# A chunk's one-hot kept in PSUM instead of SBUF, in a graph network kernel

## The chip, the cores and the metric

One core of a Trainium2 chip runs the whole program. The time is the device's own, in microseconds (us), from launch to end; lower is better. Its engines are TensorE (PE; weight loads PEld), VectorE (DVE), ScalarE (ACT), GpSimd (POOL) and SyncE (SP, which only issues DMAs here). SBUF is the working memory, PSUM the eight banks that TensorE writes into.

## What is computed

Two graph layers over 6250 nodes of 160 features (64 scalars, 32 vectors) and 200000 edges sorted by destination. Each layer gathers the source node's row of every edge, combines it with the edge's four harmonics y (y0 scalar, y1 vector) and sums over the edges of a destination. Layer 0 also weighs every edge with a small network on 8 radial numbers. Cut to what matters:

```
h = silu(edge_scalars @ fcW1 / sqrt(8));  w = h @ fcW2 / sqrt(64)      # layer 0: 192 weights an edge
xs, xv = f_s[edge_src], f_v[edge_src]                                   # the gather
outA = wA * xs * y0;            outD = wD * einsum('eud,ed->eu', xv, y1) / sqrt(3)
outB = wB * xs * y1;            outC = wC * xv * y0
agg = segment_sum(concat([outA, outD, outB, outC]), edge_dst)           # the sum over edges
x = layernorm(x + cos * sc + sin * (agg @ W2))                          # layer 0
m = segment_sum(products of x[src] with e0, e1 and W1..W5, dst)         # layer 1, no edge weights
x = layernorm(x + x + relu(m @ W))
```

The weights commute with the sum, so the kernel first sums over edges the products of the row and each of the 4 harmonics, and maps the sums of each node afterwards.

## The kernel before

After `load_and_embed`, `sum_over_edges` runs once for each layer, with `close_layer_0` in between. A chunk is 7 tiles of 128 edges, so a layer has 224 chunks, and four chunks make one turn of the loops (`RING` = 4). As the edges are sorted by destination, a chunk's destinations nearly always lie in one window of 32 nodes. The engines work on a chunk like this:

- POOL (L481) gathers 7 x 128 rows by indirect DMA into one of 4 ring slots. It may reuse a slot when `w_used` (layer 0) or `chunk_summed` (layer 1) says so. Its program is a straight list of 1563 gathers for a layer.
- PE, layer 0 only: L559 makes the hidden layer, ACT applies silu (L699), and L573 makes the edge weights into the four banks `w_banks`, in two groups: banks 0 and 1, then 2 and 3. Each group waits for `w_used`, which says how many banks of the chunk before VectorE has read.
- VectorE in `weigh`, layer 0 only: `product` = weights (PSUM) times gathered rows (SBUF), 4 times L753 and 7 times L758, with one count of `w_used` for each bank. Then in `make_spread`: L769 compares each edge's destination with the window's 32 nodes, which gives the one-hot `chosen` (7 x 32 numbers a partition), and L773 multiplies it with the edge's 4 harmonics, giving `spread` (7 x 128 numbers).
- PE: L588 sums over the edges of the chunk, `window` = spread^T times product (layer 0) or times gathered rows (layer 1), 7 matrix products of f32, each traced as two.
- SP (L532) loads the window's 128 rows of the running total from HBM into the only `slab`; VectorE adds `window` to it (L790 and L793 in layer 0, L787 in layer 1); SP stores it (L534). The next load waits until this store has landed. PE's next window waits for the add.
- Every four chunks: in layer 0 VectorE splits radial data in three (L97 to L105), behind the add of every fourth chunk; PE and ACT map one tile of finished nodes.

VectorE's order for chunk c is `weigh(c + 1)`, `first_spread(c + 1)`, then the add of chunk c. PE's is the weights of c + 1, the hidden layer of c + 2, the window of c. `chosen` has two places in SBUF by turns. If a chunk has edges beyond its window, a loop repeats spread, window and add with the next 32 nodes (`base`); 225 passes are made in each layer.

Of the kernel before, what the change touches and what calls it, by code (L numbers as in the profile page):

```python
# [21 lines left out]
ALU = mybir.AluOpType  # L22
# [6 lines left out]
P = 128  # L29
# [3 lines left out]
NY = 4  # L33
# [3 lines left out]
CH = 7  # L37
# [6 lines left out]
WIN = P // NY  # L44
# [286 lines left out]
def sum_over_edges(nc, io, keep, layer, result=None):  # L331

    weighted = layer == 0
# [3 lines left out]
    with ExitStack() as ctx:  # L337
        def sb(name, shape, dt=F32):
            return ctx.enter_context(nc.sbuf_tensor(f"{name}{layer}", shape, dt))

        def sem(name):
            return ctx.enter_context(nc.semaphore(f"{name}{layer}"))

        def psum(name, shape):
            return ctx.enter_context(nc.psum_tensor(f"{name}{layer}", shape, F32))

        gathered = sb("gathered", [P, RING, CH, D])
        spread = sb("spread", [P, 2, CH, P])
        chosen = sb("chosen", [P, 2, CH, WIN])
        base = sb("base", [P, 1])  # L350
        slab = sb("slab", [P, D])
        sums = sb("sums", [P, ROW])
# [8 lines left out]
        if weighted:  # L361
            product = sb("product", [P, 2, CH, PROD])
            radial = sb("radial", [2 * K_HALF, 2, SPAN], BF16)
            raw = sb("raw", [P, SUB])
            rest = sb("rest", [P, SUB])
            parts = sb("parts", [P, 3, SUB], BF16)
            hidden = sb("hidden", [2 * HID, SPAN])
            hid_bank = psum("hid_bank", [2 * HID, 512])
            w_banks = psum("w_banks", [P, 4, 512])

        rows_in = [sem(f"rows_in_slot{q}_") for q in range(RING)]
        radial_in = [sem("radial_in_even"), sem("radial_in_odd")]
# [3 lines left out]
        w_used = sem("w_used")  # L376
        chunk_summed = sem("chunk_summed")
        spread_ready = sem("spread_ready")
        more_spread = sem("more_spread")
# [28 lines left out]
        NB = len(banks_of)  # L408
# [145 lines left out]
        def _(pe):  # L554
# [23 lines left out]
            passes = pe.alloc_register(f"pe_passes{layer}")  # L578
            extra = pe.alloc_register(f"pe_extra{layer}")
# [3 lines left out]
            def sum_window(h, n, made, count):  # L583

                pe.wait_ge(window_added, n + 1)
                pe.wait_ge(made, count + 1)
                for k in range(CH):
                    mm = pe.matmul(window[:, 0:width], spread[:, h % 2, k, :],  # L588
                                   product[:, h % 2, k, :] if weighted else gathered[:, h, k, :],
                                   start=(k == 0), stop=(k == CH - 1))  # L590
                mm.then_inc(window_ready, 1)
                pe.reg_add(passes, passes, 1)

            def sum_windows(c, i, h):
                if not weighted:
                    pe.wait_ge(rows_in[h], rows_landed(c, i, h))
                sum_window(h, pe.snap(passes), spread_ready, c)
                lo, hi = bounds(pe, c)
                with pe.If(hi - lo >= WIN):
                    with pe.Fori(lo + WIN, hi + 1, WIN):  # L600
                        sum_window(h, pe.snap(passes), more_spread, pe.snap(extra))
                        pe.reg_add(extra, extra, 1)

            def turn_node(tile):
# [136 lines left out]
        def _(dve):  # L741
            passes = dve.alloc_register(f"dve_passes{layer}")
            dve.reg_mov(passes, 0)

            def weigh(c, i, h):

                slot, half = h % RING, h % 2
                dve.wait_ge(rows_in[slot], rows_landed(c, i, h))
                for b, tiles in enumerate(banks_of):
                    m, pair = len(tiles), slice(tiles[0], tiles[-1] + 1)  # L750
                    dve.wait_ge(w_ready, c * NB + b + 1)
                    w = w_banks[:, b, 0:m * WNUM].rearrange("p (t w) -> p t w", t=m)
                    nc.vector.tensor_tensor(  # L753
                        product[:, half, pair, :].rearrange("p t (a f) -> p t a f", a=2)[:, :, :, 0:MUL0],
                        w[:, :, 0:2 * MUL0].rearrange("p t (a f) -> p t a f", a=2),
                        gathered[:, slot, pair, 0:MUL0].unsqueeze(2).broadcast_to([P, m, 2, MUL0]), ALU.mult)
                    for j, k in enumerate(tiles):
                        last = nc.vector.tensor_tensor(  # L758
                            product[:, half, k, :].rearrange("p (a f) -> p a f", a=2)[:, :, MUL0:D].rearrange(
                                "p a (c u) -> p a c u", c=3),  # L760
                            w[:, j, 2 * MUL0:].rearrange("p (a u) -> p a u", a=2).unsqueeze(2).broadcast_to(
                                [P, 2, 3, MUL1]),
                            gathered[:, slot, k, MUL0:D].rearrange("p (c u) -> p c u", c=3).unsqueeze(1).broadcast_to(
                                [P, 2, 3, MUL1]), ALU.mult)
                    last.then_inc(w_used, 1)

            def make_spread(c, h, first, made):

                nc.vector.scalar_tensor_tensor(  # L769
                    chosen[:, h % 2, :, :], keep["dst"][:, bass.ds(c * CH, CH)].unsqueeze(2).broadcast_to([P, CH, WIN]), first,  # L770
                    keep["window_nodes"][:].unsqueeze(1).broadcast_to([P, CH, WIN]), ALU.subtract, ALU.is_equal)
                dve.drain()
                nc.vector.tensor_tensor(  # L773
                    spread[:, h % 2, :, :].rearrange("p k (n d) -> p k n d", d=NY),
                    chosen[:, h % 2, :, :].unsqueeze(3).broadcast_to([P, CH, WIN, NY]),
                    keep["y"][:, bass.ds(c * CH, CH), :].unsqueeze(2).broadcast_to([P, CH, WIN, NY]),
                    ALU.mult).then_inc(made, 1)

            def first_spread(c, h):

                make_spread(c, h, keep["first_node"][:, bass.ds(c, 1)], spread_ready)

            def add_window(n):
                dve.wait_ge(slab_in, n * 16 + 16)
# [12 lines left out]
            def sum_windows(c, h):  # L797
                lo, hi = bounds(dve, c)
                add_window(dve.snap(passes))
                with dve.If(hi - lo >= WIN):  # L800
                    nc.vector.tensor_copy(base[:], keep["first_node"][:, bass.ds(c, 1)])
                    with dve.Fori(lo + WIN, hi + 1, WIN):
                        n = dve.snap(passes)
                        dve.drain()
                        nc.vector.tensor_scalar(base[:], base[:], float(WIN), None, ALU.add)
                        dve.drain()
                        make_spread(c, h, base[:], more_spread)
                        add_window(n)
                dve.sem_inc(chunk_summed, 1)

# [227 lines left out]
def build(nc, io, out):  # L1038
    with ExitStack() as ctx:
# [32 lines left out]
        }  # L1072
        load_and_embed(nc, io, keep)
        sum_over_edges(nc, io, keep, 0)
        close_layer_0(nc, io, keep)
        sum_over_edges(nc, io, keep, 1, out)


# [118 lines left out]
```

## Time and profile before

| | us |
|---|---|
| median of 3 runs | 4297.35 (4295.93 to 4299.34) |
| profiled execution | 4312.12 |
| its span, first to last instruction | 4310.3 |
| gathers of layer 0, first and last start | 103.6 and 2158.6 |
| gathers of layer 1, first and last start | 2254.0 and 4286.1 |
| busy: PE, DVE, ACT, POOL | 2691.9, 1874.3, 310.9, 3129.5 |

The profiled execution took 14.8 us more than the median; 1.8 us of it lie outside the span. A row of L481 tells how long POOL's instruction took, not how long the data were under way. "issue" is time in which an engine waited for nothing that the profile shows.

### The profile page before, as it was taken

What the parts mean: (1) busy time and instruction counts of PE and PEld (TensorE: products, weight loads), DVE (VectorE), ACT (ScalarE), POOL (GpSimd) and SP (SyncE); (2) the same over time, 40 slices, a digit from 0 to 9 for tenths busy, and PEclk for the clock granted to TensorE, in tenths of its full rate; (3) what the DMA queues carried; (4) which work ended last, traced back from release to release, by engine and by line L of the source; (5) the groups of instructions that cost most, each with busy time, mean ns of one, the idle gap of its engine ahead of it and who ended that gap; (6) DMA issues with size and microseconds to landing.
All of it is one profiled execution on the core that took longest, in us unless ns stands there. A gap on an engine that the chain in (4) does not pass through costs nothing. (4 is left out here: it accounts for less than half of the span.)

```text
span 4310.3 us, 59771 instructions
## 1 busy us (share of the span) xinstructions
PE 2691.9 (62%) x11254; PEld 2111.7 (49%) x11367; DVE 1874.3 (43%) x4943; ACT 310.9 (7%) x777; POOL 3129.5 (73%) x3136
## 2 busy tenths in 40 slices
PE   8677777777777777777734554545545445445455
PEld 4455555555555555555524444444444444444444
DVE  3556566666666666665651222222222222222222
ACT  2000000000000000000030000000000000000000
POOL 0777777777777777777707777777777777777776
PEclk9888888889888989889965666666666666666666
DMA  5665554444454445444423333333333333333333
GB/s 167 180 171 169 156 130 131 129 129 131 130 132 128 130 129 130 130 129 123 129 64 83 92 93 90 93 89 92 92 89 93 90 92 94 88 91 93 88 94 78
DMA packets 440366, 491.28 MB, mean 114 GB/s; under 512 B 140033, under 2 KB 360769, under 8 KB 440065
## 3 DMA queue, kind: packets, MB, share of 16 engines
q0 software_dynamic: 150672, 260.45, 25.7%
q1 hardware_dynamic: 164240, 136.26, 10.5%
q10 hardware_dynamic: 125408, 94.14, 7.1%
q14 instruction: 39, 0.31, 0.0%
q8 instruction: 7, 0.11, 0.0%
HBM read 376.19 MB, written 114.37 MB: 114 GB/s over the span
## 5 line engine op out<-in xcount | busy, mean ns | idle before, releaser
L481 POOL DMA_INDIRECT gathered<-x_table,edge_src x1563 | 1557.1, 996 | 570.3 <-issue 475.5
L481 POOL DMA_INDIRECT gathered<-src_table,edge_src x1563 | 1568.7, 1004 | 541.9 <-issue 467.6
L588 PE MATMUL window<-gathered,spread 128*128 128x160 f32 x3150 | 885.3, 470 | 1075.9 <-DMA gathered<-x_table,edge_src 1049.6
L588 PE MATMUL window<-product,spread 128*128 128x320 f32 x3150 | 1100.4, 511 | 446.2 <-DVE slab L793 423.9
L588 PEld LDWEIGHTS window<-gathered,spread 128*128 128x128 f32 x3150 | 807.6, 324 | 1143.4 <-issue 1065.0
L588 PEld LDWEIGHTS window<-product,spread 128*128 128x128 f32 x3150 | 695.8, 226 | 763.0 <-DVE slab L793 362.8
L787 DVE TENSOR_TENSOR slab<-window,slab 128x160 f32<-128x160 f32 x225 | 72.9, 324 | 1350.8 <-PE window L588 1343.5
L773 DVE TENSOR_TENSOR spread<-chosen,edge_y 128x896 f32<-128x896 f32 x450 | 492.1, 1093 | 72.2 <-issue 71.6
L758 DVE TENSOR_TENSOR product<-w_banks,gathered 128x192 f32<-128x192 f32 x1568 | 486.5, 345 | 0.0
L753 DVE TENSOR_TENSOR product<-w_banks,gathered 128x256 f32<-128x256 f32 (+1 forms) x896 | 340.6, 380 | 236.4 <-DMA gathered<-src_table,edge_src 171.7
L573 PE MATMUL w_banks<-fc,hidden 64*128 64x192 f32 x3136 | 363.2, 342 | 60.2 <-DVE product L758 38.1
L573 PEld LDWEIGHTS w_banks<-fc,hidden 64*128 64x128 f32 x3136 | 285.4, 187 | 125.1 <-DVE product L758 74.6
L790 DVE SCALAR_TENSOR_TENSOR slab<-window,harmonic_mask,slab 128x160 f32<-128x160 f32 x225 | 86.3, 384 | 459.3 <-DMA slab<-total 444.5
L699 ACT ACTIVATE hidden<-hid_bank 128x512 f32<-128x512 f32 x224 | 133.7, 597 | 1487.2 <-DVE parts L105 761.9
L769 DVE SCALAR_TENSOR_TENSOR chosen<-edge_dst,first_node,window_nodes 128x224 f32<-128x224 f32 x448 | 199.8, 446 | 87.7 <-issue 80.4
L615 PEld LDWEIGHTS map_bank<-map,turned 128*128 128x128 f32 x980 | 178.1, 231 | 10.1 <-ACT turned L645 2.5
L615 PE MATMUL map_bank<-map,turned 128*128 128x161 f32 (+1 forms) x980 | 181.2, 341 | 1.7 <-ACT turned L645 1.7
L644 ACT COPY turned<-turn_bank 128x512 f32<-128x512 f32 x98 | 57.3, 585 | 1252.7 <-PE map_bank L609 1252.7
L793 DVE SCALAR_TENSOR_TENSOR slab<-window,harmonic_mask,slab 128x160 f32<-128x160 f32 x225 | 86.3, 384 | 24.6 <-issue 11.9
L609 PE MATMUL turn_bank<-identity,sums 128*128 128x128 f32 x392 | 72.3, 317 | 12.7 <-DMA sums<-total 12.7
L609 PEld LDWEIGHTS turn_bank<-identity,sums 128*128 128x128 f32 x392 | 61.3, 171 | 24.8 <-issue 13.5
L218 PE MATMUL embed_banks<-embed_a,xt_a 128*128 128x256 f32 x98 | 59.9, 715 | 10.9 <-DMA xt_b<-in_x_t 10.9
(104 smaller groups left out, 614.4 us busy)
## 6 DMA issues: line engine op xcount, KB each, us to landing
slab<-total SPq DMA_DIRECT2D x452, 80.0 KB, 2.0
total<-slab SPq DMA_DIRECT2D x450, 80.0 KB
sums<-total SPq DMA_DIRECT2D x98, 320.0 KB, 3.4
radial<-radial_parts ACTq DMA_DIRECT2D x224, 128.0 KB
radial_parts<-parts ACTq DMA_DIRECT2D x165, 168.0 KB
gathered<-src_table,edge_src POOLq DMA_INDIRECT x1563
gathered<-x_table,edge_src POOLq DMA_INDIRECT x1563
total<-zeros ACTq DMA_DIRECT2D x55, 320.0 KB
```

Source lines behind the costliest of these rows:

```text
L481: pool.indirect_dma_start(gathered[0:rows, h, k, :], None, table, bass.IndirectOffsetOnAxis(keep["src"][0:rows, t:t + 1], axis=0),).then_i ...
L573: mm = pe.matmul(w_banks[:, b, j * WNUM:(j + 1) * WNUM], hidden[part, at:at + P], keep["fc2"][part, :], start=True, stop=True)
L588: mm = pe.matmul(window[:, 0:width], spread[:, h % 2, k, :], product[:, h % 2, k, :] if weighted else gathered[:, h, k, :], start=(k == 0) ...
L609: mm = pe.transpose(out, sums[:, k * P:(k + 1) * P], keep["identity"][:])
L615: mm = pe.matmul(results, turned[:, k * P:(k + 1) * P], node_map[:, k, :], start=(k == 0), stop=(k == BLOCKS - 1))
L699: nc.scalar.activation(hidden[:], hid_bank[:, 0:SPAN], ACT.Silu, scale=float(1 / np.sqrt(RAD))).then_inc(hid_active, 1)
L753: nc.vector.tensor_tensor(product[:, half, pair, :].rearrange("p t (a f) -> p t a f", a=2)[:, :, :, 0:MUL0], w[:, :, 0:2 * MUL0].rearrange ...
L758: last = nc.vector.tensor_tensor(product[:, half, k, :].rearrange("p (a f) -> p a f", a=2)[:, :, MUL0:D].rearrange("p a (c u) -> p a c u", ...
L769: nc.vector.scalar_tensor_tensor(chosen[:, h % 2, :, :], keep["dst"][:, bass.ds(c * CH, CH)].unsqueeze(2).broadcast_to([P, CH, WIN]), firs ...
L773: nc.vector.tensor_tensor(spread[:, h % 2, :, :].rearrange("p k (n d) -> p k n d", d=NY), chosen[:, h % 2, :, :].unsqueeze(3).broadcast_to ...
L790: nc.vector.scalar_tensor_tensor(slab[:], window[:, 0:D], keep["harmonic_mask"][:, 0:1], slab[:], ALU.mult, ALU.add)
L793: nc.vector.scalar_tensor_tensor(slab[:], window[:, D:PROD], keep["harmonic_mask"][:, 1:2], slab[:], ALU.mult, ALU.add).then_inc(window_ad ...
```

## The change

The one-hot `chosen` moves from SBUF to PSUM. In layer 0 the banks are all taken, so it stands in columns 288 to 511 of the third weight bank, of which tile 6's weights use the first 192. In layer 1 it has a bank of its own. There is one place, no longer two, and a drain ahead of L769 (now L779) keeps the new one-hot behind what VectorE did before. A repeated pass in layer 0 keeps its one-hot in SBUF (`late_chosen`). So that PE writes nothing into the third bank while the one-hot there is in use, the fourth count of a chunk's `w_used` is now made by the spread multiplication (L783) instead of the last product: PE's second group of weights, PE's window, and POOL's reuse of a slot wait for it.

```diff
--- before.py
+++ after.py
@@ -346,7 +346,8 @@
 
         gathered = sb("gathered", [P, RING, CH, D])
         spread = sb("spread", [P, 2, CH, P])
-        chosen = sb("chosen", [P, 2, CH, WIN])
+        if weighted:
+            late_chosen = sb("late_chosen", [P, CH, WIN])
         base = sb("base", [P, 1])
         slab = sb("slab", [P, D])
         sums = sb("sums", [P, ROW])
@@ -367,6 +368,10 @@
             hidden = sb("hidden", [2 * HID, SPAN])
             hid_bank = psum("hid_bank", [2 * HID, 512])
             w_banks = psum("w_banks", [P, 4, 512])
+            chosen = w_banks[:, 2, 512 - CH * WIN:].rearrange("p (k n) -> p k n", n=WIN)
+        else:
+            chosen = psum("chosen", [P, 512])[:, 0:CH * WIN].rearrange("p (k n) -> p k n", n=WIN)
+            late_chosen = chosen
 
         rows_in = [sem(f"rows_in_slot{q}_") for q in range(RING)]
         radial_in = [sem("radial_in_even"), sem("radial_in_odd")]
@@ -583,7 +588,7 @@
             def sum_window(h, n, made, count):
 
                 pe.wait_ge(window_added, n + 1)
-                pe.wait_ge(made, count + 1)
+                pe.wait_ge(made, count)
                 for k in range(CH):
                     mm = pe.matmul(window[:, 0:width], spread[:, h % 2, k, :],
                                    product[:, h % 2, k, :] if weighted else gathered[:, h, k, :],
@@ -594,11 +599,14 @@
             def sum_windows(c, i, h):
                 if not weighted:
                     pe.wait_ge(rows_in[h], rows_landed(c, i, h))
-                sum_window(h, pe.snap(passes), spread_ready, c)
+                if weighted:
+                    sum_window(h, pe.snap(passes), w_used, (c + 1) * NB)
+                else:
+                    sum_window(h, pe.snap(passes), spread_ready, c + 1)
                 lo, hi = bounds(pe, c)
                 with pe.If(hi - lo >= WIN):
                     with pe.Fori(lo + WIN, hi + 1, WIN):
-                        sum_window(h, pe.snap(passes), more_spread, pe.snap(extra))
+                        sum_window(h, pe.snap(passes), more_spread, pe.snap(extra) + 1)
                         pe.reg_add(extra, extra, 1)
 
             def turn_node(tile):
@@ -762,23 +770,26 @@
                                 [P, 2, 3, MUL1]),
                             gathered[:, slot, k, MUL0:D].rearrange("p (c u) -> p c u", c=3).unsqueeze(1).broadcast_to(
                                 [P, 2, 3, MUL1]), ALU.mult)
-                    last.then_inc(w_used, 1)
-
-            def make_spread(c, h, first, made):
-
+                    if b < NB - 1:
+                        last.then_inc(w_used, 1)
+
+            def make_spread(c, h, first, place):
+
+                dve.drain()
                 nc.vector.scalar_tensor_tensor(
-                    chosen[:, h % 2, :, :], keep["dst"][:, bass.ds(c * CH, CH)].unsqueeze(2).broadcast_to([P, CH, WIN]), first,
+                    place, keep["dst"][:, bass.ds(c * CH, CH)].unsqueeze(2).broadcast_to([P, CH, WIN]), first,
                     keep["window_nodes"][:].unsqueeze(1).broadcast_to([P, CH, WIN]), ALU.subtract, ALU.is_equal)
                 dve.drain()
-                nc.vector.tensor_tensor(
+                return nc.vector.tensor_tensor(
                     spread[:, h % 2, :, :].rearrange("p k (n d) -> p k n d", d=NY),
-                    chosen[:, h % 2, :, :].unsqueeze(3).broadcast_to([P, CH, WIN, NY]),
+                    place.unsqueeze(3).broadcast_to([P, CH, WIN, NY]),
                     keep["y"][:, bass.ds(c * CH, CH), :].unsqueeze(2).broadcast_to([P, CH, WIN, NY]),
-                    ALU.mult).then_inc(made, 1)
+                    ALU.mult)
 
             def first_spread(c, h):
 
-                make_spread(c, h, keep["first_node"][:, bass.ds(c, 1)], spread_ready)
+                made = make_spread(c, h, keep["first_node"][:, bass.ds(c, 1)], chosen)
+                made.then_inc(w_used if weighted else spread_ready, 1)
 
             def add_window(n):
                 dve.wait_ge(slab_in, n * 16 + 16)
@@ -804,7 +815,7 @@
                         dve.drain()
                         nc.vector.tensor_scalar(base[:], base[:], float(WIN), None, ALU.add)
                         dve.drain()
-                        make_spread(c, h, base[:], more_spread)
+                        make_spread(c, h, base[:], late_chosen[:]).then_inc(more_spread, 1)
                         add_window(n)
                 dve.sem_inc(chunk_summed, 1)
```

On VectorE, in the loop of layer 0, the end of a chunk's products and its spread (ISA rows are register work of the sequencer; drains are not listed). Before:

```order
L753 TENSOR_TENSOR product<-w_banks,gathered 128x4x64 [waits w_ready0]
L758 TENSOR_TENSOR product<-w_banks,gathered 128x2x96 x2
L769 ISA
L769 SCALAR_TENSOR_TENSOR chosen<-edge_dst,first_node,window_nodes 128x224
L773 ISA
L773 TENSOR_TENSOR spread<-chosen,edge_y 128x896
```

and now:

```order
L761 TENSOR_TENSOR product<-w_banks,gathered 128x4x64 [waits w_ready0]
L766 TENSOR_TENSOR product<-w_banks,gathered 128x2x96 x2
L779 ISA
L779 SCALAR_TENSOR_TENSOR w_banks<-edge_dst,first_node,window_nodes 128x224
L783 ISA
L783 TENSOR_TENSOR spread<-w_banks,edge_y 128x896
```

The order is the same; the comparison writes into `w_banks` and the multiplication reads there. Nothing else moved on this engine.

On TensorE, in the loop of layer 0, the second group of weights, the hidden layer and the window. Before:

```order
L573 MATMUL w_banks<-fc,hidden 128x192 [waits w_used0]
L573 MATMUL w_banks<-fc,hidden 128x192 x2
L556 ISA
L559 MATMUL hid_bank<-radial,fc 128x512 [waits hid_active0,radial_in_even0]
L597 ISA
L586 REGISTER_ALU [waits window_added0]
L588 MATMUL window<-product,spread 128x320 [waits spread_ready0]
L588 MATMUL window<-product,spread 128x320 x6
```

and now:

```order
L578 MATMUL w_banks<-fc,hidden 128x192 [waits w_used0]
L578 MATMUL w_banks<-fc,hidden 128x192 x2
L561 ISA
L564 MATMUL hid_bank<-radial,fc 128x512 [waits hid_active0,radial_in_even0]
L603 ISA
L591 ISA [waits window_added0]
L593 MATMUL window<-product,spread 128x320 [waits w_used0]
L593 MATMUL window<-product,spread 128x320 x6
```

The order is again the same; the window's wait is for `w_used`, whose fourth count of a chunk is the spread's, and the first row's wait for `w_used` includes that count too. POOL's rows are unchanged but for the count's new meaning.

## Rows read from the trace of the kernel before

**Rows 1.** Page, chain that ended last: share of the span by engine, by line.

```profile
POOL 36%; issue 11%; DMA 0%; PE 0%; DVE 0%; SPq 0%; POOLq 0%; ACT 0%; DVEq 0%; ACTq 0%
POOL gathered L481 36%; PE window L588 0%; DMA gathered<-x_table,edge_src 0%; PE map_bank L615 0%; DMA sums<-total 0%; DMA slab<-total 0%; DMA total<-slab 0%; POOLq L337 0%; PE turn_bank L609 0%; DVE slab L787 0%; SPq L459 0%; SPq L460 0%; DVE rows L836 0%; SPq L534 0%; DVE stats L825 0%
```

**Rows 2.** Waits of POOL: us in total, times, longest.

```profile
POOL gathered L481 <- DVE product L758: 19.7, 28, 5.4
```

**Rows 3.** Page, groups: count | busy us, mean ns | idle before.

```profile
L481 POOL DMA_INDIRECT gathered<-x_table,edge_src x1563 | 1557.1, 996 | 570.3 <-issue 475.5
L481 POOL DMA_INDIRECT gathered<-src_table,edge_src x1563 | 1568.7, 1004 | 541.9 <-issue 467.6
L588 PE MATMUL window<-gathered,spread 128*128 128x160 f32 x3150 | 885.3, 470 | 1075.9 <-DMA gathered<-x_table,edge_src 1049.6
...
L773 DVE TENSOR_TENSOR spread<-chosen,edge_y 128x896 f32<-128x896 f32 x450 | 492.1, 1093 | 72.2 <-issue 71.6
L758 DVE TENSOR_TENSOR product<-w_banks,gathered 128x192 f32<-128x192 f32 x1568 | 486.5, 345 | 0.0
L753 DVE TENSOR_TENSOR product<-w_banks,gathered 128x256 f32<-128x256 f32 (+1 forms) x896 | 340.6, 380 | 236.4 <-DMA gathered<-src_table,edge_src 171.7
...
L769 DVE SCALAR_TENSOR_TENSOR chosen<-edge_dst,first_node,window_nodes 128x224 f32<-128x224 f32 x448 | 199.8, 446 | 87.7 <-issue 80.4
```

**Rows 4.** Line L481 by layer: ns min/median/max, first and last start.

```profile
L481 POOL DMA_INDIRECT gathered<-src_table,edge_src x1563: 906/946/1852, 103.6 to 2158.6; - x196
L481 POOL DMA_INDIRECT gathered<-x_table,edge_src x1563: 903/946/1862, 2254.0 to 4286.1; - x196
```

**Rows 5.** Timeline of layer 0, VectorE and POOL: start, duration, [idle before].

```profile
1002.00 1.09 DVE L773 TENSOR_TENSOR spread<-chosen,edge_y 128x896 f32<-128x896 f32 x1 [0.16 <-issue]
...
1002.42 1.50 POOL L481 DMA_INDIRECT gathered<-src_table,edge_src  x1 [0.30 <-issue]
...
1004.11 0.42 DVE L753 TENSOR_TENSOR product<-w_banks,gathered 128x256 f32<-128x256 f32 x1 [0.18 <-issue]
1004.22 0.95 POOL L481 DMA_INDIRECT gathered<-src_table,edge_src  x1 [0.30 <-issue]
...
1007.77 1.09 DVE L773 TENSOR_TENSOR spread<-chosen,edge_y 128x896 f32<-128x896 f32 x1 [0.16 <-issue]
...
1007.97 1.71 POOL L481 DMA_INDIRECT gathered<-src_table,edge_src  x1 [0.30 <-issue]
```

**Rows 6.** Waits of VectorE in 655:1083.

```profile
DVE slab L790 <- DMA slab<-total: 108.6, 33, 5.5
...
DVE product L753 <- DMA gathered<-src_table,edge_src: 4.7, 3, 3.2
```

**Rows 7.** Waits of VectorE in 1083:1954.

```profile
DVE product L753 <- DMA gathered<-src_table,edge_src: 147.8, 54, 5.4
DVE slab L790 <- DMA slab<-total: 121.9, 53, 6.5
```

**Rows 8.** Windows, L773 alone: length, busy (count), clock, DMA share, GB/s.

```profile
655.00:1083.00 428.00, 52.49 (x48) 0.89 0.50 130
1083.00:1954.00 871.00, 105.08 (x96) 0.88 0.50 130
```

**Rows 9.** Timeline of one pass with a split ahead of it.

```profile
886.60 0.36 SPq L534 DMA_DIRECT2D total<-slab  x1
...
888.96 0.34 SPq L532 DMA_DIRECT2D slab<-total  x1
...
891.19 0.61 DVE L758 TENSOR_TENSOR product<-w_banks,gathered 128x192 f32<-128x192 f32 x2
891.72 0.43 DVE L769 SCALAR_TENSOR_TENSOR chosen<-edge_dst,first_node,window_nodes 128x224 f32<-128x224 f32 x1
...
892.32 1.09 DVE L773 TENSOR_TENSOR spread<-chosen,edge_y 128x896 f32<-128x896 f32 x1 [0.16 <-issue]
...
893.39 0.38 DVE L790 SCALAR_TENSOR_TENSOR slab<-window,harmonic_mask,slab 128x160 f32<-128x160 f32 x1
```

## The prediction

> **What bounds the kernel now.** I read the chain that ended last first. Nearly half the span is POOL's gather, L481, and the time between two of its instructions [rows 1]; hardly any other engine is on that chain. POOL starts 1563 gathers for each layer, one behind the other. Its waits say whether anything holds it: only 19.7 us in the span were spent waiting for a free ring slot [rows 2]. The rest of its idle time is the 0.30 us ahead of every gather [rows 5]. So a layer lasts as long as its 1563 gathers, unless the consumers fall back by a whole ring.
>
> How long is a gather? The median is 946 ns in both layers and the longest over 1850 ns [rows 4], but the means are 1004 and 996 ns [rows 3]. Something lengthens a few gathers. The excess over the median is 1563 x 58 ns = 90.7 us in layer 0 and 1563 x 50 ns = 78.2 us in layer 1.
>
> The timeline shows what does it. The spread multiplication L773 runs from 1002.00 to 1003.09; a gather begun at 1002.42 lasts 1.50 us and ends 0.83 us after it. The next L773 ends at 1008.86; a gather begun at 1007.97 lasts 1.71 us and ends 0.82 us after it [rows 5]. A gather that begins under L773 does its first part, 0.126 us (946 less 820 ns), only once L773 has ended. If gathers begin at any phase, one each 0.946 + 0.303 = 1.249 us, a spread of 1.093 us [rows 3] costs (1.093 - 0.126)^2 / (2 x 1.249) = 0.374 us on average, 84 us for the 225 of a layer. That is within 8% of both excesses, so L773 explains nearly all of them.
>
> Is it that L773 reads two SBUF tiles, or only that it is long? The products L753 and L758 are multiplications of the same kind, writing SBUF, but with one operand in PSUM. A gather begun under L753 at 1004.22 lasts 0.95 us [rows 5]. Together they are busy 340.6 + 486.5 = 827 us of layer 0 [rows 3], more than three times as long as its spreads; were they to block, the median of layer 0 could not equal that of layer 1, which has none [rows 4]. I take it that a second SBUF operand blocks and a PSUM operand does not.
>
> The Trainium skill ("SBUF — State Buffer", Who interferes with whom) has a rule for this: a VectorE instruction with two SBUF inputs takes the read interface that GpSimd shares, against a GpSimd instruction that reads SBUF. The trace agrees, by the 1.50 and 1.71 us above. The same section infers that descriptor generation needs the write interface, so that tensor_tensor should not stall it. That speaks against this change; by it the gain would be nothing, and the 1.71 us gather contradicts it.
>
> **The change, part by part.**
>
> *Layer 1.* L773 no longer blocks. What remains is L769 ahead of it, which still reads two SBUF tiles. It lasts 446 ns [rows 3]; at an even phase it costs (0.446 - 0.126)^2 / (2 x 1.249) = 0.041 us, 9 us for 224. The lower bound is nothing. I take 6. The gain of POOL is 78 - 6 = 72 us. Does it arrive? PE waited 1049.6 us for gathered rows in layer 1 [rows 3], 4.7 us per chunk, while each chunk becomes only 72 / 224 = 0.32 us shorter. The new drain and the waits are hidden in that too. All 72 us count.
>
> *Layer 0, POOL.* 90.7 us of excess, less 6 for L769 and less some 5 for the split's two subtractions every fourth chunk (two SBUF operands, 224 elements like L769; an estimate: 2 x 56 x 0.041 us): 80 us at most.
>
> *Layer 0, consumers.* Here I do not believe the 80 us. Each window needs the slab loaded, added to and stored before the next may load. In 655:1083 VectorE waited for gathered rows only 3 times, 4.7 us, and for the slab load 108.6 us [rows 6]: the gather wasn't limiting there, though 48 chunks took 428 us, 8.92 us each [rows 8]. In 1083:1954 it waited 147.8 us for rows [rows 7], and 96 chunks took 871 us, 9.07 us each [rows 8]. So the consumers' own pace is 8.92 us, and POOL's would be 7 x 1.249 = 8.74, with what remains of blocking 8.79. A faster POOL can therefore lower 9.07 only to 8.92: 96 x 0.15 = 14 us. Ahead of 655 POOL was already held back by slots [rows 2] and behind 1954 a second window in one chunk makes the slab the limit, so I count nothing there.
>
> *The added drain.* Without it L769 starts 0.08 us before L758 ends (891.72 against 891.19 + 0.61); behind a drain L773 starts 0.17 us after L769 ends [rows 9]. So a drain costs about 0.2 us of VectorE. In most passes VectorE then waits for the slab and nothing is lost. But once in four chunks it splits radial data between two adds: the slab load issued at 888.96 took some 2 us, yet the add came only at 893.39, right behind L773 [rows 9]. There the drain counts: 56 x 0.2 = 11 us. With no such cover anywhere it would be 224 x 0.2 = 45 us.
>
> *PSUM as target and source.* No row has VectorE writing PSUM. The nearest is L769 itself, 446 ns into SBUF; the bounds are 0 and, as far as a PSUM operand may add, what L753 shows: 256 elements in 0.42 us [rows 5], 267 ns for the elements at L773's rate of about 1.04 ns and 0.15 us fixed, as in L773 (1.09 us for 896). So reading PSUM adds nothing that can be seen. I take 0 for both; 0.1 us each would be 56 x 0.2 = 11 us more in layer 0.
>
> *The waits.* The counts let TensorE write the one-hot's bank only after the spread. So the second group of L573, the hidden layer behind it, and POOL's slot release wait for L773's end, some 1.7 us after the last product (0.44 + 0.16 + 1.09). Queued behind it on PE are L559 and the window L588. L588 must wait for the add anyway, which comes after L773; at worst it starts 0.4 us after the add, and ends long before the next slab arrives. Slots come free 1.7 us later, once, where POOL is held: at most 2 us. I take 0.
>
> *Sum.* Layer 1: 72. Layer 0: 14 - 11 = 3. Together 75 us off the profiled execution's 4312 us: 4237. That execution is 14.8 us above the median of the three runs; the same 75 us from 4297.35 gives **4222 us**.
>
> **The rivals.**
>
> *A, the forecast:* layer 0 is held by the slab, net -10 to +30 us there. 4195 to 4235. For it: three waits for rows in 428 us. 0.62.
>
> *B, layer 0 follows POOL.* Slab transfers share the DMA engines with the gathers and ACT's loads, so the consumers' pace isn't a constant; a shifted transfer may shorten it. Gain 35 to 80 us there, 4145 to 4190. For it: slab loads of 2 us beside ones of 5. Against: gathers would be denser, not rarer. 0.17.
>
> *C, layer 0 gets slower by more than 10 us,* because hidden-layer work is late and its radial load falls on the slab's, or the drains lie bare (45 us instead of 11). Layer 1 keeps its gain: 4235 to 4275. 0.13.
>
> *D, the other side:* the block belongs to the length or the second operand (edge_y, still SBUF) and not to the pair. Then POOL gains nothing and layer 0 pays its drains: 4297 + 11 = 4308, slower; without the drains, the same. It decides if gathers begun under the new spread still end 0.82 us after it. Against: L753 and L758, which have an SBUF operand as well. 0.05 (0.03 slower, 0.02 same).
>
> *E, reading the one-hot four times from PSUM makes the spread slow.* Layer 1 can bear several us. Layer 0 must lose over 72 + 9 us, with one VectorE-bound pass in four: 81 / 56 = 1.4 us per spread. L753 rules most of this out. 4306 and more: 0.03 (0.02 slower, 0.01 same).
>
> **How the numbers follow.** Two runs of this kernel can be told apart from about 0.2%, 9 us. A, B and C are faster by more: 0.92. Same 0.03, slower 0.05. The range takes A, most of C and the upper half of B: 4160 to 4255. A's own is 4195 to 4235.
>
> **What would show it.** The mean of L481 near 950 ns in layer 1, and no gather above 1.3 us there; gathers begun under the new spread last 946 ns. The gather's time from first to last 72 us shorter in layer 1. In layer 0, POOL's wait for product or spread grows from 19.7 us to about 60 to 80 us (its gain that the consumers don't follow), and VectorE's wait for rows shrinks to almost nothing. The spread stays at 1.09 us. The prediction is wrong if the pace of layer 0 isn't near 8.9 us, or if gathers stay long.

## The result and the profile after

| | before | changed |
|---|---|---|
| median, us | 4296.64 (4293.18 to 4299.34, 4 runs) | 4235.18 (4234.2 to 4243.03, 4 runs) |
| ratio | | 0.9846, 95% interval 0.9828 to 0.9863 |
| profiled execution, us | 4312.12 | 4243.03 |

The change makes the kernel faster by 61.5 us, 1.5%, where 75 were forecast. Forecast and time lie 13 us apart, and 4235 is within the forecast range of 4160 to 4255.

Here are the page's groups of the changed kernel (count | busy us, mean ns | idle before). They answer to [rows 3]: L486 is the gather (was L481), L783 the spread (L773), L779 the comparison (L769).

```profile
L486 POOL DMA_INDIRECT gathered<-src_table,edge_src x1563 | 1485.6, 950 | 615.9 <-issue 461.0
L486 POOL DMA_INDIRECT gathered<-x_table,edge_src x1563 | 1482.8, 949 | 584.5 <-issue 475.8
L593 PE MATMUL window<-gathered,spread 128*128 128x160 f32 x3150 | 869.7, 464 | 1026.7 <-DMA gathered<-x_table,edge_src 982.6
...
L783 DVE TENSOR_TENSOR spread<-chosen,edge_y 128x896 f32<-128x896 f32 x225 | 245.7, 1092 | 36.1 <-issue 35.8
L783 DVE TENSOR_TENSOR spread<-w_banks,edge_y 128x896 f32<-128x896 f32 x224 | 244.6, 1092 | 36.0 <-issue 35.7
...
L779 DVE SCALAR_TENSOR_TENSOR chosen<-edge_dst,first_node,window_nodes 128x224 f32<-128x224 f32 x224 | 103.5, 462 | 94.8 <-issue 87.7
L779 DVE SCALAR_TENSOR_TENSOR w_banks<-edge_dst,first_node,window_nodes 128x224 f32<-128x224 f32 x224 | 103.2, 461 | 43.4 <-issue 43.1
```

Both layers' gathers now last 950 ns on average, and the spread takes the same 1092 ns out of PSUM as it took out of SBUF. But look at the idle time ahead of the gathers of layer 0: it grew from 541.9 to 615.9 us. The line's own view (ns min/median/max, first and last start), which answers to [rows 4], says what that means:

```profile
L486 POOL DMA_INDIRECT gathered<-src_table,edge_src x1563: 899/946/1173, 103.6 to 2149.5; - x196
L486 POOL DMA_INDIRECT gathered<-x_table,edge_src x1563: 903/946/1158, 2259.0 to 4216.7; - x196
```

No gather is above 1.2 us any more; the longest had been 1.86. Layer 1's gathers take 1957.7 us from first to last start instead of 2032.1: 74 us less. Layer 0's take 2045.9 instead of 2055.0, only 9 less. Those 9 us don't arrive: from the start of the last gather of layer 0 to that of the first of layer 1, 109.5 us now pass instead of 95.4, as POOL runs further ahead of the engines that it then waits for. So layer 1 begins at 2259.0, 5 us *later* than before. Layer 0 gained nothing.

The timeline of layer 0 shows the mechanism and its limit. Gathers begun under the spread, at 1134.15 and 1116.64, last 0.95 and 0.94 us. One begun under the comparison, at 1125.39, still lasts a little longer, 0.98 us:

```profile
1116.35 1.09 DVE L783 TENSOR_TENSOR spread<-w_banks,edge_y 128x896 f32<-128x896 f32 x1 [0.16 <-issue]
1116.64 0.94 POOL L486 DMA_INDIRECT gathered<-src_table,edge_src  x1 [0.30 <-issue]
...
1125.10 0.46 DVE L779 SCALAR_TENSOR_TENSOR w_banks<-edge_dst,first_node,window_nodes 128x224 f32<-128x224 f32 x1 [0.19 <-issue]
1125.39 0.98 POOL L486 DMA_INDIRECT gathered<-src_table,edge_src  x1 [0.30 <-issue]
...
1133.49 1.09 DVE L783 TENSOR_TENSOR spread<-w_banks,edge_y 128x896 f32<-128x896 f32 x1 [0.16 <-issue]
1134.15 0.95 POOL L486 DMA_INDIRECT gathered<-src_table,edge_src  x1 [0.30 <-issue]
1134.64 0.92 PE L578 MATMUL w_banks<-fc,hidden 64*128 64x192 f32 x6 [0.76 <-DVE spread L783]
```

The last row is the price of the shared bank: the second group of weights waits for the spread. POOL now does too. These are its own waits (us in total, times, longest), where [rows 2] had 19.7 us:

```profile
POOL gathered L486 <- DVE spread L783: 97.8, 44, 8.3
...
POOL gathered L486 <- DVE product L766: 2.4, 8, 0.3
```

So POOL finds its four slots full and is held by the consumers, the engines that work on what it gathered. Next are VectorE's waits in 1083:1954 (compare [rows 7]) and the number of spreads in the two stretches (compare [rows 8], which has the same 48 and 96):

```profile
DVE slab L801 <- DMA slab<-total: 225.6, 70, 6.3
```

```profile
655.00:1083.00 428.00, 52.35 (x48) 0.89 0.49 131
1083.00:1954.00 871.00, 104.85 (x96) 0.88 0.49 130
```

Waits for gathered rows, 147.8 us in this stretch before, aren't there any more, yet no chunk more was done in it. A count of chunks can hide up to 9 us, so the start times decide: from the 105th spread to the 201st, which is the same 96 chunks, it is 873.0 us before (1084.7 to 1957.7) and 873.9 us now (1087.8 to 1961.7). VectorE's wait for the slab grew from 121.9 to 225.6 us in place of the wait for rows.

### The profile page after: what moved, and what is told of

Its sections match the earlier page's. It is cut to its first block and busy times, and to the rows that moved or that the text cites. A ratio compares the mean times of both kernels' runs of the same rounds, so it can differ in the third digit from the quotient of the medians.

```text
span 4240.9 us, 60276 instructions
## 1 busy us (share of the span) xinstructions
PE 2672.4 (63%) x11254; PEld 2081.8 (49%) x11367; DVE 1899.9 (45%) x4943; ACT 311.1 (7%) x777; POOL 2972.0 (70%) x3136
## 5 line engine op out<-in xcount | busy, mean ns | idle before, releaser
L486 POOL DMA_INDIRECT gathered<-src_table,edge_src x1563 | 1485.6, 950 | 615.9 <-issue 461.0
L486 POOL DMA_INDIRECT gathered<-x_table,edge_src x1563 | 1482.8, 949 | 584.5 <-issue 475.8
L593 PE MATMUL window<-gathered,spread 128*128 128x160 f32 x3150 | 869.7, 464 | 1026.7 <-DMA gathered<-x_table,edge_src 982.6
L593 PEld LDWEIGHTS window<-gathered,spread 128*128 128x128 f32 x3150 | 791.8, 318 | 1095.9 <-issue 968.5
L578 PE MATMUL w_banks<-fc,hidden 64*128 64x192 f32 x3136 | 381.0, 346 | 72.9 <-DVE spread L783 50.4
L783 DVE TENSOR_TENSOR spread<-chosen,edge_y 128x896 f32<-128x896 f32 x225 | 245.7, 1092 | 36.1 <-issue 35.8
L783 DVE TENSOR_TENSOR spread<-w_banks,edge_y 128x896 f32<-128x896 f32 x224 | 244.6, 1092 | 36.0 <-issue 35.7
L623 PEld LDWEIGHTS map_bank<-map,turned 128*128 128x128 f32 x980 | 167.5, 219 | 10.1 <-ACT turned L653 2.5
L779 DVE SCALAR_TENSOR_TENSOR chosen<-edge_dst,first_node,window_nodes 128x224 f32<-128x224 f32 x224 | 103.5, 462 | 94.8 <-issue 87.7
L779 DVE SCALAR_TENSOR_TENSOR w_banks<-edge_dst,first_node,window_nodes 128x224 f32<-128x224 f32 x224 | 103.2, 461 | 43.4 <-issue 43.1
```

Of the source, the lines that this page charges most:

```text
L486: pool.indirect_dma_start(gathered[0:rows, h, k, :], None, table, bass.IndirectOffsetOnAxis(keep["src"][0:rows, t:t + 1], axis=0),).then_i ...
L578: mm = pe.matmul(w_banks[:, b, j * WNUM:(j + 1) * WNUM], hidden[part, at:at + P], keep["fc2"][part, :], start=True, stop=True)
L593: mm = pe.matmul(window[:, 0:width], spread[:, h % 2, k, :], product[:, h % 2, k, :] if weighted else gathered[:, h, k, :], start=(k == 0) ...
L623: mm = pe.matmul(results, turned[:, k * P:(k + 1) * P], node_map[:, k, :], start=(k == 0), stop=(k == BLOCKS - 1))
L779: nc.vector.scalar_tensor_tensor(place, keep["dst"][:, bass.ds(c * CH, CH)].unsqueeze(2).broadcast_to([P, CH, WIN]), first, keep["window_n ...
L783: return nc.vector.tensor_tensor(spread[:, h % 2, :, :].rearrange("p k (n d) -> p k n d", d=NY), place.unsqueeze(3).broadcast_to([P, CH, W ...
```

## The experiments

The runs of one kernel scatter: 23 runs of the kernel before took 4291 to 4317 us. Each experiment is therefore compared with runs of the kernel before that were made beside it on the same chip, as a ratio with its 95% interval, which reaches 5 to 9 us to either side. Where a few us matter, the sections of the profiles are compared as well. S is the theory that the slab's chain (load, add, store, next load) holds layer 0, and that the change made this chain longer. Code cuts are shortened.

**One layer at a time.** Layer 1 alone:

```diff
+        if not weighted:
+            one_hot = psum("chosen", [P, 512])[:, 0:CH * WIN].rearrange("p (k n) -> p k n", n=WIN)
...
+                place = chosen[:, h % 2, :, :] if weighted else one_hot
+                if not weighted:
+                    dve.drain()
```

> Only layer 1's one-hot is in PSUM (with its drain); layer 0 is as before. Theory S (the slab's chain of load, add and store holds layer 0, and the change made that chain longer, so all that was gained is layer 1's): the gathers of layer 1, first to last start, take 1958 us instead of 2032, layer 0 stays, and the time is 4297 - 74 = 4223 us, below the full change's 4235. Rival N (layer 0 isn't changed by the edit, the 13 us missing are scatter): 4235 us, as the full change. Rival B (layer 0 had gained as well, and layer 1 less): above 4240.

Measured 4240.76 us against 4301.25 of the kernel before beside it, ratio 0.9846 (0.9826 to 0.9865): the full change's ratio to the digit. The gathers of layer 1 took the 1958 us that were expected:

```profile
L484 POOL DMA_INDIRECT gathered<-src_table,edge_src x1563: 903/946/1865, 103.3 to 2161.6; - x196
L484 POOL DMA_INDIRECT gathered<-x_table,edge_src x1563: 903/946/1160, 2257.9 to 4216.2; - x196
```

All that is gained comes from layer 1. The expectations were written for a kernel before at 4297 us; on that scale the ratio gives 4231, which is nearer to rival N's 4235 than to S's 4223. That layer 0's edit costs 13 us on top isn't confirmed by the time. Rival B's 4240 is met by the bare number alone: layer 1 didn't gain less. Layer 0 alone:

```diff
+            two = sb("chosen", [P, 2, CH, WIN])          # layer 1, as before
...
+                if weighted:
+                    dve.drain()
...
+                    chosen if weighted else two[:, h % 2, :, :]
```

> Only layer 0's one-hot is in PSUM, with its counts and its drain; layer 1 is as before. Theory S: gathers of layer 0 last 950 ns on average, POOL waits some 100 us for slots, and the time is 4297 + 13 = 4310 us. Rival N: 4297. If layer 0 gained: below 4290.

Measured 4303.12 us, ratio 0.9997 (0.9983 to 1.001): nothing gained, nothing lost that can be told, as N has it and not the 4310 us of S. Its gathers of layer 0 are as fast as the changed kernel's, and POOL gives it all back in waits for slots (106.6 us, behind `spread`):

```profile
L485 POOL DMA_INDIRECT gathered<-src_table,edge_src x1563 | 1486.0, 951 | 624.1 <-issue 462.2 <-DVE spread L783 106.6 <-POOLq L117 54.7
```

**What layer 0's own additions cost.** The counts alone, then the full change without layer 0's drain:

```diff
 # counts only: one-hot in SBUF, w_used's fourth count by the spread
+                    if b < NB - 1:
+                        last.then_inc(w_used, 1)
+                made.then_inc(w_used if weighted else spread_ready, 1)
 # no drain in layer 0
-                dve.drain()
+                if not weighted:
+                    dve.drain()
```

> One-hot in two places of SBUF as before, in both layers, no added drain; only the counts are those of the change: in layer 0 the fourth count of w_used comes with the spread. Theory S with the counts as the cause (the second group of weights and the hidden layer come later, and with them ACT's radial load meets the slab's load or store): layer 0 is 8 to 13 us longer, 4305 to 4310 us. Rival V (VectorE's own added drain ahead of the add behind a split is the cause): no difference, 4297.

> The full change without the drain ahead of the comparison in layer 0 (layer 1 keeps it). Rival V (the drain, 0.2 us of VectorE in the one pass of four in which the add waits for VectorE, is what layer 0 lost): 11 us less than the full change, 4224 us. Theory S with the counts as the cause: within 3 us of the full change, 4232 to 4236.

Counts only: 4303.97 us, ratio 1.0007 (0.9992 to 1.0021). Without the drain: 4233.07 us, ratio 0.9829 (0.9807 to 0.985), against the full change's 0.9846. Both differences are within the scatter: neither the counts nor the drain is shown to cost anything, and neither is shown to be free. The two expectations for the run without the drain, 4224 and 4232 to 4236, can't be told apart by it. The sections of the profiles say a little more. From the first gather of layer 0 to the first of layer 1, the old layer 0 took 2150.4, 2141.3, 2154.6 and 2145.6 us in four executions (the profile before, its repetition, and the two kernels with layer 1 alone changed); with the one-hot in PSUM 2155.4, 2162.7 and 2155.5 (changed, layer 0 alone, without drain). That is 10 us more on average, with a scatter of 13, so a loss is likely and not shown. With the counts alone it was 2152.7 us, between the two groups.

**Is it the slab's chain?** Leave out the store of the slab in layer 0, in both kernels. The sums then stay at zero, so these two kernels serve to find the time and nothing else:

```diff
-                    sp.dma_start(rows, slab[:]).then_inc(slab_stored, 16)
+                    if weighted:
+                        sp.sem_inc(slab_stored, 16)
+                    else:
+                        sp.dma_start(rows, slab[:]).then_inc(slab_stored, 16)
```

> The kernel before, but in layer 0 the slab isn't stored: SyncE raises the count itself. Left out: the 225 stores of the running total, so layer 0's sums stay at zero and the values differ; every wait and all other work stay. This takes some 3.5 us of store out of each pass of the slab's chain. Theory S: the gather alone then paces layer 0, 1563 x (1004 + 303 ns) = 2043 us from first to last start instead of 2055, and the time is 4297 - 12 = 4285 us. Without theory S (the slab's chain has no part in layer 0's pace) also 4285 to 4297: this run is the base for the next.

> The changed kernel with the same stores of layer 0 left out (sums stay at zero). Theory S: with the chain short, layer 0 follows the faster gathers, 1563 x (950 + 303 ns) = 1958 us from first to last start, nearly 90 us less than the run without stores of the kernel before; with layer 1's 64 us together 145 to 150 us less than that run, about 4140 us. Rival (something else holds layer 0, VectorE, the counts or PE): layer 0 gains less than 30 us over the run without stores of the kernel before, and the time stays above 4190.

Measured 4273.9 us for the kernel before (ratio 0.9918, 0.9899 to 0.9937) and 4151.41 for the changed one (0.9636, 0.9618 to 0.9654). With the chain shortened, the same change is worth 122.5 us, twice the 61.5. First and last gathers, before and then changed, both without stores:

```profile
L481 POOL DMA_INDIRECT gathered<-src_table,edge_src x1563: 904/947/1856, 103.4 to 2122.1; - x196
L481 POOL DMA_INDIRECT gathered<-x_table,edge_src x1563: 903/947/1864, 2216.3 to 4244.9; - x196
```

```profile
L486 POOL DMA_INDIRECT gathered<-src_table,edge_src x1563: 903/946/1748, 102.9 to 2073.3; - x196
L486 POOL DMA_INDIRECT gathered<-x_table,edge_src x1563: 899/946/1152, 2166.8 to 4124.3; - x196
```

Layer 0 gains 48 us (2018.7 to 1970.4 from first to last start), layer 1 gains 71. In POOL's waits of the second the slot waits are all but gone, and VectorE waits for rows again (its waits in 1083:1954):

```profile
POOL gathered L486 <- DVE spread L786: 8.6, 9, 4.3
```

```profile
DVE product L764 <- DMA gathered<-src_table,edge_src: 192.6, 72, 4.0
DVE slab L804 <- DMA slab<-total: 35.5, 26, 3.2
```

The first half of S is shown: the slab's chain holds layer 0. The drain, the counts and the shared bank are all in this kernel, and layer 0 follows POOL, so none of them is what held it. The second half, that the change made the chain longer, isn't shown. Nor does this run part two ways in which the stores may hold layer 0, their place in the chain and the load that they put on the DMA engines beside the slab's own load; the last experiment below leaves the stores in and moves one transfer, and layer 0 gains by that too.

Both sizes were off. Without its stores the kernel before gained 35 us instead of 12, and the change then brought 122.5 instead of 145 to 150. Much of both is one thing: without the stores the gathers of the kernel before averaged 988 ns in layer 0, not 1004, which is 25 us for 1563 of them.

**How long was layer 1 before?** The kernel before once more:

> The kernel before once more, for the scatter of its layer 1 alone. In the profile that the prediction was made from, layer 1's gathers took 996 ns on average and 2032 us from first to last start; in two experiments with the same layer 1 they took 989 ns and 2022 us. If the first profile was at the long end, this one has 986 to 992 ns again and 2018 to 2026 us; if the experiments were the odd ones, 996 ns and 2032 us.

One run, 4299.18 us. Its layer 1 took

```profile
L481 POOL DMA_INDIRECT gathered<-x_table,edge_src x1563 | 1553.5, 994 | 573.8 <-issue 475.5 <-POOLq L863 97.9 <-DVEq L809 0.3
```

and 2028.4 us from first to last start: between the two expectations. In six executions with the old layer 1 these were 2032.1, 2028.4, 2022.1, 2021.7, 2028.6 and 2030.4 us; in five with the new one 1957.5 to 1960.0. So the profile that I predicted from had the longest of six, by 5 us over their mean of 2027. The gain of layer 1 is 69 us. The new layer 1 scatters less than the old; I read that as the old one's blocked time depending on how gathers and spreads fall together.

**Is it two SBUF operands?** The comparison still had two. Put the 32 node numbers into PSUM as well, in layer 1 (layer 0 as before):

```diff
+            numbers = psum("numbers", [P, 512])[:, 0:WIN]
...
+                nc.vector.tensor_copy(numbers, keep["window_nodes"][:])
...
-                    keep["window_nodes"][:].unsqueeze(1)
+                    (keep["window_nodes"][:] if weighted else numbers).unsqueeze(1)
```

> Only layer 1 is changed, and there the window's 32 node numbers stand in PSUM as well, so the comparison too has only one SBUF operand. If two SBUF operands are what blocks, no gather of layer 1 begun under the comparison is long any more, their mean is 946 ns instead of 949, and 5 us are gained over the version with layer 1 alone: the gathers of layer 1 take 1953 us, the time is 4230 to 4236 us. If writing PSUM or the instruction's length matters, the mean stays at 949 ns.

Measured 4234.68 us, ratio 0.9826 (0.9808 to 0.9844). The time can't tell 5 us, the page can:

```profile
L485 POOL DMA_INDIRECT gathered<-x_table,edge_src x1563 | 1478.8, 946 | 569.4 <-issue 475.9
...
L776 DVE SCALAR_TENSOR_TENSOR chosen<-edge_dst,first_node,numbers 128x224 f32<-128x224 f32 x224 | 101.9, 455 | 91.3 <-issue 91.1
```

The mean is now the median, 946 ns, and the gathers take 1953.8 us (2248.9 to 4202.7), with an instruction nearly as long as before (455 ns) that still writes PSUM. The last kernel below has the same comparison, and its gathers of layer 1 take 1953.4 us. The pair of SBUF operands is what blocks.

**A use of it.** In the changed kernel SyncE loads the 320 KB sums of a finished tile of nodes ahead of the first slab load of four, and that slab load is late by it. Move the sums' load one pass on, where VectorE is late anyway for its split:

```diff
-                if_ready(sp, i, begun, load_node)
+                if not weighted:
+                    if_ready(sp, i, begun, load_node)
                 for h in range(RING):
                     add_windows(i * RING + h, early)
+                    if weighted and h == 0:
+                        if_ready(sp, i, begun, load_node)
```

> The changed kernel, and in layer 0 SyncE loads a finished node tile's sums (320 KB) behind the slab pass of the first chunk of four instead of ahead of it. In the profile of the changed kernel the slab load behind the sums starts 2.3 us after the store has landed, elsewhere 0.2 us; one place later it stands where VectorE, not the slab, is late by 2.6 us. Theory S: the slab's chain gets up to 56 x 2 = 110 us shorter and layer 0 follows POOL as far as 8.79 us a chunk: 50 to 70 us less than the full change, 4165 to 4185 us. If layer 0 is held by VectorE, PE or the counts: within 10 us of the full change, 4235.

> The kernel before with the same move of the sums' load in layer 0. Theory S: its layer 0 is then paced by the gathers alone, so it gains only some 12 to 25 us, as the run without stores did (its 0.8%): 4275 to 4290 us. If it gains as much as the changed kernel does, the move is worth what it is worth without the change, and theory S is wrong in that POOL was the other bound.

> The changed kernel with the sums' load moved, without the drain ahead of the comparison in layer 0, and with layer 1's 32 node numbers in PSUM. Theory S: 5 us less in layer 1, and up to 5 us less in layer 0 than the run with the sums' load moved alone: 4160 to 4178 us, faster than both kernels.

| | us | ratio to before (interval) |
|---|---|---|
| changed, sums later | 4209.84 | 0.9798 (0.9779 to 0.9818) |
| before, sums later | 4289.58 | 0.9987 (0.9975 to 1.0) |
| all: sums later, no drain in layer 0, numbers in PSUM | 4199.28 | 0.9772 (0.9752 to 0.9793) |

The last beats both kernels, the one before by 2.3% and the changed one by 0.7%. The move is worth 0.5% with the change and 0.1% without, as S has it: before, POOL was the other bound. But all three gains were below what I had expected: 25 us instead of 50 to 70 in the changed kernel, 5 instead of 12 to 25 in the kernel before, and 4199 us instead of 4160 to 4178 for all together. The counts in the two stretches, for the changed kernel with the sums later:

```profile
655.00:1083.00 428.00, 53.50 (x49) 0.90 0.49 134
1083.00:1954.00 871.00, 107.00 (x98) 0.89 0.49 133
```

871 / 98 = 8.89 us a chunk, not yet POOL's 8.79. Its POOL still waits for slots, and VectorE for the slab in 1083:1954:

```profile
POOL gathered L486 <- DVE spread L786: 68.5, 51, 6.6
```

```profile
DVE slab L804 <- DMA slab<-total: 206.4, 90, 3.8
```

SyncE's timeline shows the same 2.1 us between the sums' load and the slab's, only in another pass. The changed kernel:

```profile
1091.24 0.35 SPq L539 DMA_DIRECT2D total<-slab  x1
1098.44 0.34 SPq L506 DMA_DIRECT2D sums<-total  x1
1100.52 0.34 SPq L537 DMA_DIRECT2D slab<-total  x1
1104.02 0.35 SPq L539 DMA_DIRECT2D total<-slab  x1
1106.39 0.34 SPq L537 DMA_DIRECT2D slab<-total  x1
```

and with the sums later:

```profile
1087.13 0.34 SPq L537 DMA_DIRECT2D slab<-total  x1
1091.02 0.36 SPq L539 DMA_DIRECT2D total<-slab  x1
1092.98 0.33 SPq L506 DMA_DIRECT2D sums<-total  x1
1095.05 0.33 SPq L537 DMA_DIRECT2D slab<-total  x1
1101.37 0.36 SPq L539 DMA_DIRECT2D total<-slab  x1
```

In the second, the slab load behind the sums is followed by its store 6.3 us later, not 3.5 us as in the first. That isn't one pass alone. In all 31 such passes between 655 and 1954 us the add waited for this load, and began 5.2 us after it was issued on average, against 3.2 us in the changed kernel. In return the sums' load goes out 2.1 us after the store ahead of it, where it was 5.4. I read this as the slab waiting behind the sums' data. The part of the gain that is missing would be there, but no run took the two transfers apart.

## Why the prediction came out as it did

*What blocks POOL, and that PSUM frees it.* This was right. The mean of L486 is 949 to 950 ns (forecast "near 950"), the longest 1.16 us in layer 1 (forecast below 1.3), and the spread stayed at 1.09 us. Rival D fell with the first profile by the gathers begun under the spread, E by the spread's 1.09 us. The rule of the Trainium skill ("SBUF — State Buffer", Who interferes with whom) that a second SBUF input contends agrees with the trace (1.71 us before, 0.95 us now). Its inference that tensor_tensor spares descriptor generation would leave these gathers alone, and that is contradicted by the same two numbers, and by the 994 and 946 ns of layer 1 before and with both one-hot and numbers in PSUM. Which part of a gather is held up, the reading of its indices or the writing of its descriptors, no run shows.

*Layer 1, 72 us.* It was 69 over all profiles, and 74 between the two of before and after. The comparison's remainder, taken at 6 us, is 4 to 6 (1957.7 to 1960.0 against 1953.8). Hidden work stayed hidden: PE still waits 982.6 us for rows.

*Layer 0, POOL's own part, "80 us at most".* Right in size: its gathers were busy for 1485.6 us instead of 1568.7, 83 us less. None of it reached the time.

*Layer 0, the drain (11 us) and the waits (0).* Not shown either way. What the executions above give for all additions together is a section 10 us longer, with 13 of scatter.

*Layer 0, "the consumers' own pace is 8.92 us".* This is the step that failed, and with it the 14 us. In 1083:1954 the changed kernel is free of any wait for rows and still needs 873.9 us for the 96 chunks that took 873.0 before, 9.1 us each. I had taken the 147.8 us that VectorE waited for rows there as time that the chunks lost to POOL. But the same view had 121.9 us of wait for the slab as well, and the wait for the one was followed by a longer wait for the other, 225.6 us as it turned out.

The 8.92 us were also taken from one stretch of one execution and used for another. The 48 chunks of that stretch, measured from spread to spread, took 426 to 434 us in five executions with layer 0's one-hot in SBUF, and 433 to 439 in three with it in PSUM. The 0.15 us a chunk that was to be gained is as large as this scatter. Layer 0's gain was thus 0, not 14, and its additions cost 0 to 10: 59 to 69 us in all, which holds the 61.5 measured, where the forecast had 72 + 14 - 11 = 75.

There is some luck in how near the forecast came. The 14 us that didn't come stood beside 11 us of cost for the drain, which no run shows. If the drain costs nothing, the two misses nearly cancel.

*What would show it.* POOL's slot waits were forecast at 60 to 80 us and came to 100; the wait for rows was forecast to vanish and did; the pace near 8.9 us, named as a sign, came out as 9.0 and 9.1. What I called A, layer 0 held by the slab, is what happened, with its term a size too large. Its own range, 4195 to 4235, ended at the measured 4235, where that of C began. C's claim, over 10 us lost in layer 0, isn't shown and isn't ruled out.

## What to carry to other kernels

If a POOL queue of indirect DMAs paces a kernel, compare mean and median of its instruction: the difference times the count is what something takes from it, and the timeline shows under which instruction. In this kernel, moving one of the two SBUF operands of that instruction into PSUM took the block away and left its length as it was (1093 and 1092 ns). Before a gain is booked in a loop with a second chain, add up all the waits of the engine in which both chains meet: a wait for the one that would only be followed by a wait for the other is worth nothing.

## What the runs showed of the hardware

- A gather begun under a VectorE instruction with two SBUF operands ends 0.82 us after that instruction; under one with a PSUM operand it takes its 0.946 us. In the kernel before, between 1083 and 1700 us, 36 gathers near a spread were lengthened, and each ended 0.81 to 0.83 us after it. They began 0.08 us or more after the spread's start; the four begun in its first 0.04 us took 0.95 us. With the node numbers in PSUM too, no gather begun under the comparison between 2300 and 3200 us took more than 0.95 us.
- VectorE's multiplication of 896 f32 takes 1092 ns with one operand in PSUM, 1093 with both in SBUF. The table of the Trainium skill ("VectorE: DVE Perf Modes", The TRN2 errata) gives a larger fixed part to PSUM sources; the difference is not seen here. The same section's formula for the f32 `tensor_tensor` add, (N + 151) / 0.96 ns, gives an estimate of 1091 ns for our multiplication, and the trace agrees with it for either place.
- The comparison of 224 elements takes 461 ns into PSUM and 446 into SBUF, but the drain ahead of it is part of these 15 ns. In layer 0 and without the drain it is 453 and 448 ns into PSUM in two kernels and 437 ns into SBUF.
- With the block gone, the gathers of layer 1 agree within 2.5 us in five executions; with it, six spread over 10.
